# Softmax of each wide pair moved ahead of the last pair's rest, attended products in two banks, border and end reordered

**Trace summary.** How to read it: one execution, slowest core, us unless ns; L and a number is a source line. 1 busy time by engine, 2 the same in 40 slices (tenths; PEclk the granted TensorE clock), 3 DMA queues, 4 the chain that set the end, 5 groups by cost and what they waited for, 6 DMA issues and landing times.

```text
span 272.0 us, 5820 instructions; the slowest of 8 cores (268.4 to 272.0 us)
## 1 busy us (share of the span) xinstructions
PE 250.6 (92%) x2254; PEld 224.6 (83%) x2254; DVE 163.1 (60%) x376; ACT 144.7 (53%) x320; POOL 150.0 (55%) x146
## 2 busy tenths in 40 slices
PE   7889999999998999999998899989998979988796
PEld 7588988999987889999987799769677858777795
DVE  3576545645457455646444775394777885697642
ACT  2177765665672476665666341577076393465331
POOL 2176978887784758777766340675110255169400
PEclk9999999999999999999999999999999999999999
DMA  6966498865775235233444040000030000400001
GB/s 117 236 252 193 128 336 251 255 199 214 234 241 194 63 133 196 95 129 129 154 157 154 0 157 0 0 4 0 13 145 0 2 2 0 154 2 4 0 2 39
DMA packets 8096, 31.17 MB, mean 115 GB/s; under 512 B 898, under 2 KB 1542, under 8 KB 5382
## 3 DMA queue, kind: packets, MB, share of 16 engines
q1 hardware_dynamic: 8064, 30.81, 35.0%
q10 hardware_dynamic: 6, 0.00, 0.0%
HBM read 30.55 MB, written 0.26 MB: 113 GB/s over the span
## 4 chain that ended last, share of the span: by engine, by line
PE 53%; DVE 18%; ACT 7%; issue 7%; POOL 6%; DMA 6%; SPq 1%; ACTq 0%
PE ps L98 8%; PE ps L99 7%; PE ps L100 7%; DMA raw<-in_weights 6%; PE ps L695 6%; POOL w_lo L227 5%; PE ps L344 4%; PE ps L675 3%; PE ps L1224 2%; DVE c_lo L939 2%; ACT c_hi L819 2%; DVE weight L918 2%; PE ps L684 2%; DVE score L1947 2%; PE ps L1215 1%
## 5 line engine op out<-in xcount | busy, mean ns | idle before, releaser
L227 POOL TENSOR_TENSOR w_lo<-raw,w_hi 128x512 fp32r<-128x512 f32 x77 | 99.0, 1301 | 31.9 <-ACT w_hi L221 29.7
L221 ACT ACTIVATE w_hi<-raw 128x512 fp32r<-128x512 f32 x77 | 45.6, 626 | 5.3 <-DMA raw<-in_weights 4.9
L939 DVE SCALAR_TENSOR_TENSOR c_lo<-ps,cols,c_hi 128x256 fp32r<-128x256 f32 x32 | 14.0, 479 | 25.0 <-ACT c_hi L819 25.0
L344 PE MATMUL ps<-ident 128*128 128x128 f32 x206 | 27.6, 279 | 0.0
L98 PE MATMUL ps<-h_hi,w_hi 128*128 128x256 f32 x92 | 26.5, 288 | 0.3 <-DVE h_lo L421 0.3
L100 PE MATMUL ps<-h_hi,w_lo 128*128 128x256 f32 x92 | 25.8, 281 | 0.0
L99 PE MATMUL ps<-h_lo,w_hi 128*128 128x256 f32 x92 | 25.8, 281 | 0.0
L344 PEld LDWEIGHTS ps<-ident 128*128 128x128 f32 x206 | 24.9, 191 | 1.0 <-issue 0.7
L286 POOL TENSOR_TENSOR rstd<-spread,minus_half 128x1 f32<-128x1 f32 x14 | 7.8, 555 | 31.7 <-DVE spread L266 31.7
L819 ACT ACTIVATE c_hi<-ps,cols 128x256 fp32r<-128x256 f32 x32 | 13.5, 471 | 15.8 <-PE ps L695 15.6
L98 PE MATMUL ps<-w_hi,c_hi 128*128 128x256 f32 x64 | 19.2, 300 | 1.8 <-DVE c_lo L939 1.4
(11 more groups left out here) (191 smaller groups left out, 672.1 us busy)
## 6 DMA issues: line engine op xcount, KB each, us to landing
raw<-in_weights SPq DMA_DIRECT2D x21, 1024.0 KB, 5.6
values_raw<-in_value_rows SPq DMA_DIRECT2D x14, 256.0 KB, 6.7
raw<-in_weights SPq DMA_DIRECT2D x8, 256.0 KB, 8.8
row<-in_row SPq DMA_DIRECT2D x1, 512.0 KB, 9.1
row<-in_row SPq DMA_DIRECT2D x1, 384.0 KB, 12.7
row<-in_row SPq DMA_DIRECT2D x1, 288.0 KB, 6.8
ctx_cols<-in_ctx_cols SPq DMA_DIRECT2D x1, 256.0 KB, 3.2
x<-in_x_rows SPq DMA_DIRECT2D x1, 256.0 KB, 6.6
```

The costliest lines, as they stand in the source:

```text
L221: act.activation(core.w[w % RING][0][:, i, :], core.raw[w % RAW][:, i, :], ACT.Copy).then_inc(core.w_hi_done, 1)
L227: engine.tensor_tensor(lo[:, i, :], core.raw[w % RAW][:, i, :], hi[:, i, :].bitcast(F32), ALU.subtract).then_inc(core.apart_done.get((w, i ...
L344: pe.matmul(bank(core, at)[:, 0:P], core.ident[:], core.ident[:], start=True, stop=True)
L939: last = dve.scalar_tensor_tensor(c[s % 2][1][:, h, :], bank(core, BANK_C)[:, h * TOK:(h + 1) * TOK], col(core, "bias_v", s * HP + h), c[s ...
```

**Timings so far.**

| | us |
|---|---|
| time, median of 3 runs (lowest, highest) | 275.23 (274.25, 275.66) |
| the profiled execution, its own time | 273.91 |
| its span on the slowest core, core 2 | 272.0 |
| span of the eight cores | 268.4 to 272.0 |
| PE busy | 250.6 (92%) |
| DVE busy | 163.1 (60%) |
| ACT busy | 144.7 (53%) |
| POOL busy | 150.0 (55%) |
| POOL, low parts of weights (w_lo), 77 times | 99.0, 1.301 each |
| ACT, high parts of weights (w_hi), 77 times | 45.6, 0.626 each |

**Task.**

```python
def _cross_attention(q_in, kv_in, wq, bq, wk, bk, wv, bv, wo, bo, bias_k, bias_v):
    qh = (q_in @ wq + bq).reshape(b, q_len, H, K)
    kh = (kv_in @ wk + bk).reshape(b, t, H, K)
    vh = (kv_in @ wv + bv).reshape(b, t, H, K)
    kh = jnp.concatenate([kh, jnp.broadcast_to(bias_k, (b, 1, H, K))], axis=1)
    vh = jnp.concatenate([vh, jnp.broadcast_to(bias_v, (b, 1, H, K))], axis=1)
    logits = jnp.einsum('bqhk,bthk->bhqt', qh, kh) / scale
    weights = jax.nn.softmax(logits, axis=-1)
    ctx = jnp.einsum('bhqt,bthk->bqhk', weights, vh).reshape(b, q_len, H * K)
    return ctx @ wo + bo

h = _layer_norm(x, ln1_scale, ln1_offset)
x = x + _cross_attention(h, xf_1, ...)
h = _layer_norm(x, ln2_scale, ln2_offset)
x = x + _cross_attention(h, xf_2, ...)
h = _layer_norm(x, ln_mlp_scale, ln_mlp_offset)
x = x + (jax.nn.gelu(h @ w_fc1 + b_fc1, approximate=False) @ w_fc2 + b_fc2)
```

**Change tried.** Per pair, softmax now stands ahead of the rest of attended of the pair before, in the lists of VectorE and ScalarE. The two heads' attended products lie in two banks (the second shares the bank of the turned weights) with a count for each head. The output products go by high parts of both heads first and low parts after them, each with its own wait. At pair 8 both outputs come after the attended products of pair 7, the values of pair 9 are halved around the first tile's turn, keys of pair 10 come between queries and scores, and stay_warm products drop from 10 to 4; keys of pair 9 are taken by ScalarE there. The first queries after a norm, and the first product of each dense layer, use the high columns before the low ones are awaited. At the end the last turn of weights comes ahead of the early work of a later layer, and the output of pair 14 comes after the attended products of pair 15, in the place of 7 stay_warm products. Low parts of weights are made in another order around the borders and the dense layers. Left out below: the tables of the order of parts and the waits that read them, and a small reorder in front of the last dense layer.

```diff
...
@@ -419,6 +429,27 @@
     dve.tensor_copy(core.h[0][:, :, own], core.whole[:, :, own]).then_inc(core.h_hi_done, 1)
     dve.wait_ge(core.h_hi_done, CH * (SPLIT_OF[m] - 1) + t + 1)
     dve.tensor_tensor(core.h[1][:, :, own], core.whole[:, :, own], core.h[0][:, :, own].bitcast(F32), ALU.subtract).then_inc(core.h_lo_done, 1)
+
+
+def high_then_low(core, pe, out, stationary, moving, await_columns_low, last_of_all=True):
+
+    for ch in range(CH):
+        sh, sl = (x[:, ch, :] for x in stationary)
+        pe.matmul(out, sh, moving[0][:, ch, :], start=ch == 0, stop=False)
+        pe.matmul(out, sl, moving[0][:, ch, :], start=False, stop=False)
+    if await_columns_low is not None:
+        pe.wait_ge(*await_columns_low)
+    for ch in range(CH):
+        last = pe.matmul(out, stationary[0][:, ch, :], moving[1][:, ch, :], start=False, stop=ch == CH - 1)
+    return last
+
+
+def await_high_columns(core, pe, m):
+    pe.wait_ge(core.h_hi_done, CH * SPLIT_OF[m])
+
+
+def low_columns(core, m):
+    return core.h_lo_done, CH * (SPLIT_OF[m] + 1)
 
 
 def await_first_tile(core, pe, m):
@@ -516,6 +547,11 @@
 
     scored = bank(core, BANK_S)[:, 0:HP * NT * KEYS].rearrange("p (x k) -> p x k", k=KEYS)
 
+    def attended(h):
+
+        at = h * TOK
+        return bank(core, (BANK_C, BANK_T)[h])[:, at:at + TOK]
+
     def boundary(s):
         return s % PAIRS == 0
 
...
@@ -565,24 +601,36 @@
         split_low_part(core, pool, 1, PARTS - 1)
         split_low_part(core, pool, FIRST, PARTS - 1)
         for s in range(FIRST, ALL_PAIRS):
+            if boundary(s):
+                split_low_part(core, pool, s + 1, 0)
+                shift_values(pool, s + 1)
+                split_low_part(core, pool, s + 1, 2)
+                split_low_part(core, pool, s, 3)
+                for t in range(NT):
+                    invert_tile(core, pool, LN2, t)
+                pool.wait_ge(core.h_lo_done, CH * (SPLIT_OF[TURN_LN2] + 1))
+                split_low_part(core, pool, s + 2, 0)
+                split_low_part(core, pool, s + 1, 1)
+                shift_values(pool, s + 2)
+                split_low_part(core, pool, s + 2, 2)
+                split_low_part(core, pool, s + 1, 3)
+                split_low_part(core, pool, s + 2, 1)
+                split_low_part(core, pool, s + 2, 3)
+                continue
+            if s == PAIRS + 1:
+                pool.wait_ge(weight_done, s)
+                split_low(core, pool, s + 2)
+                continue
             if s + 1 < ALL_PAIRS:
                 shift_values(pool, s + 1)
-            if s == PAIRS + 1:
-                for i in range(1, PARTS):
+            if s == PAIRS - 1:
+                for i in range(PARTS - 1):
                     split_low_part(core, pool, s + 1, i)
-                pool.wait_ge(weight_done, s)
-                split_low(core, pool, s + 2)
             elif s != PAIRS + 2:
                 split_low(core, pool, s + 1)
             if s == PAIRS // 2:
                 pool.wait_ge(core.bias_in, 16)
                 add_bias(core, pool, NT, "bo1")
-            if boundary(s) and s > 0:
-                invert_tile(core, pool, LN2, 0)
-                pool.wait_ge(core.rows_done, NT * GAIN_OF[TURN_LN2] + 1)
-                split_low_part(core, pool, s + 2, 0)
-                invert_tile(core, pool, LN2, 1)
-                pool.wait_ge(core.h_lo_done, CH * (SPLIT_OF[TURN_LN2] + 1))
             if s == PAIRS + 2:
                 add_bias(core, pool, 2 * NT, "bo2")
 
@@ -639,25 +687,33 @@
         await_part(core, pe, s, 1)
         if s > 0:
             pe.wait_ge(q_done, s)
-        if boundary(s) or s == 1:
+        wq = part(core, s, 1, "p (h c d) -> p h c d", h=HP, c=CH)
+        if boundary(s):
+            await_high_columns(core, pe, s // PAIRS)
+            for h in range(HP):
+                last = high_then_low(core, pe, bank(core, BANK_Q)[:, h * TOK:(h + 1) * TOK], [x[:, h] for x in wq], core.h,
+                                     low_columns(core, s // PAIRS) if h == 0 else None)
+            last.then_inc(q_made, 1)
+            return
+        if s == 1:
             await_columns(core, pe, s // PAIRS)
-        wq = part(core, s, 1, "p (h c d) -> p h c d", h=HP, c=CH)
         for h in range(HP):
             for ch in range(CH):
                 last = product(pe, bank(core, BANK_Q)[:, h * TOK:(h + 1) * TOK], [x[:, h, ch, :] for x in wq], [x[:, ch, :] for x in core.h],
                                start=ch == 0, stop=ch == CH - 1)
         last.then_inc(q_made, 1)
 
-    def values(pe, s):
-        await_part(core, pe, s, 2)
-        if s > 0:
+    def values(pe, s, blocks=range(HB)):
+        if 0 in blocks:
+            await_part(core, pe, s, 2)
             pe.wait_ge(v_done, s)
         wv = part(core, s, 2, "p (c n) -> p c n", c=CH)
-        for b in range(HB):
+        for b in blocks:
             for ch in range(CH):
                 last = product(pe, bank(core, BANK_V)[:, b * HP * HD:(b + 1) * HP * HD], [x[:, ch, b * P:(b + 1) * P] for x in core.ctx],
                                [x[:, ch, :] for x in wv], start=ch == 0, stop=ch == CH - 1)
-        last.then_inc(v_made, 1)
+        if HB - 1 in blocks:
+            last.then_inc(v_made, 1)
 
     def scores(pe, s):
         pe.wait_ge(q_done, s + 1)
@@ -680,6 +736,7 @@
         pe.wait_ge(weight_done, s + 1)
         if s > 0:
             pe.wait_ge(t_done, s)
+            pe.wait_ge(c_lo_done, HP * s)
         for h in range(HP):
             last = pe.transpose(bank(core, BANK_T)[:, h * P:(h + 1) * P], weight[:, h, :], core.ident[:])
         last.then_inc(t_made, 1)
@@ -688,25 +745,32 @@
         pe.wait_ge(t_done, s + 1)
         pe.wait_ge(v_done, s + 1)
         if s > 0:
-            pe.wait_ge(c_lo_done, s)
+            pe.wait_ge(c_lo_done, HP * s)
         for h in range(HP):
-            by_sequence = bank(core, BANK_C)[:, h * TOK:(h + 1) * TOK].rearrange("p (a b q) -> p b a q", a=NT, b=HB)
+            by_sequence = attended(h).rearrange("p (a b q) -> p b a q", a=NT, b=HB)
             for b in range(HB):
                 last = pe.matmul(by_sequence[:, b], v[s % 2][:, b, h * HD:(h + 1) * HD],
                                  weight_t[s % 2][:, h, b].rearrange("p a q -> p (a q)"), start=True, stop=True)
-        last.then_inc(c_made, 1)
+            last.then_inc(c_made, 1)
 
     def output(pe, s):
         await_part(core, pe, s, 3)
-        pe.wait_ge(c_lo_done, s + 1)
         if boundary(s) and s > 0:
             pe.wait_ge(core.x_done, NT * (s // PAIRS))
         wo = part(core, s, 3, "p (h n) -> p h n", h=HP)
         first, final = s % PAIRS == 0, s % PAIRS == PAIRS - 1
         for t in range(NT):
+            made = bank(core, BANKS_O0[t])[:, 0:D]
+            high, low = (x[:, :, t * P:(t + 1) * P] for x in c[s % 2])
             for h in range(HP):
-                last = product(pe, bank(core, BANKS_O0[t])[:, 0:D], [x[:, h, t * P:(t + 1) * P] for x in c[s % 2]],
-                               [x[:, h, :] for x in wo], start=first and h == 0, stop=final and h == HP - 1)
+                if t == 0:
+                    pe.wait_ge(c_hi_done, HP * s + h + 1)
+                pe.matmul(made, high[:, h, :], wo[0][:, h, :], start=first and h == 0, stop=False)
+                pe.matmul(made, high[:, h, :], wo[1][:, h, :], start=False, stop=False)
+            for h in range(HP):
+                if t == 0:
+                    pe.wait_ge(c_lo_done, HP * s + h + 1)
+                last = pe.matmul(made, low[:, h, :], wo[0][:, h, :], start=False, stop=final and h == HP - 1)
             if t == 0:
                 last.then_inc(first_o_made, 1)
         last.then_inc(o_made, 1)
@@ -737,26 +801,25 @@
                 queries(pe, s)
                 turn_weights(pe, s - 1)
                 values(pe, s)
+                scores(pe, s)
                 attend(pe, s - 1)
-                scores(pe, s)
                 output(pe, s - 2)
             elif boundary(s):
                 keys(pe, s)
-                output(pe, s - 2)
                 turn_weights(pe, s - 1)
                 values(pe, s)
                 attend(pe, s - 1)
+                output(pe, s - 2)
+                output(pe, s - 1)
                 keys(pe, s + 1)
-                output(pe, s - 1)
-                values(pe, s + 1)
-                stay_warm(core, pe, BANK_T, 2)
+                values(pe, s + 1, (0,))
                 turn_norm_tile(core, pe, TURN_LN2, 0)
-                keys(pe, s + 2)
+                values(pe, s + 1, (1,))
                 await_first_tile(core, pe, TURN_LN2)
                 turn_norm_tile(core, pe, TURN_LN2, 1)
-                stay_warm(core, pe, BANK_T, 5)
+                stay_warm(core, pe, BANK_T, 4)
                 queries(pe, s)
-                stay_warm(core, pe, BANK_T, 3)
+                keys(pe, s + 2)
                 scores(pe, s)
             elif s == PAIRS + 1:
                 queries(pe, s)
```

(136 more changed lines are left out.)

**After the run.** Change in run time: -3.3%.

| | before | after |
|---|---|---|
| median, us (lowest, highest) | 275.2 (274.25, 275.66) | 266.44 (266.16, 266.52) |
| ratio, 95% interval | | 0.9671 (0.9634 to 0.9708) |
| span of the slowest core, us | 272.0 (core 2) | 264.3 (core 4) |
| mean span of the eight cores, us | 269.9 | 262.4 |

The time was forecast at 266.2 us. The spans fell by 7.5 to 7.7 us and the median by 8.8 us. The traced executions took 273.91 and 266.52 us by their own times, 7.4 us apart: that of the kernel before is faster than its median, so 1.3 us of the 8.8 stand in no trace.

What follows compares the result with a forecast made beforehand. A loop of waits, not one engine, was taken to set the wide attentions' pace. 275.2 - 2.5 - 3.5 - 2.9 - 0.7 = 265.6 us, put at 266.2 for waits that take over; range 262.5 to 270.5.

Steps and rivals of the forecast that it cites:

- waits that take over: Whole kernel: allowance for new waits replacing removed ones, lifting the summed 265.6 us to the forecast 266.2 us.
- Pairs: Wide attentions: softmax first readies weights early, so TensorE's 0.3 us wait goes in some nine pairs, 2.5 us.
- Border: Border after pair 7: attended products precede a 1.4 us output, second turn and queries skip low-part waits; 3.5 us.
- End: Last pair: twelve output products and a wait leave the path to the last turn, turned-weights wait covered; 2.9 us.
- Dense layers: Two dense layers: starting on high columns saves the same low part as the queries, 0.7 us.
- The strongest way to a slower kernel: Nine pairs each take 1 us more through ScalarE's in-order waits and the shared bank, 277 us; slower had chance 0.04.

**Why the prediction was right, and where not.**

The time (266.2 us forecast, 266.44 measured) and the sizes of three of its four terms held. That the time agrees within 0.3 us is in part luck: a fall of 9.0 us was forecast and the median fell by 8.8, but in the traces the stages fell by 7.5. One term came to nothing (0.7 us), 1.5 us were given back at a place that the forecast did not name, and against these stand an end that gained 0.6 us more than forecast, the 0.6 us that the forecast had taken off for waits that take over, and 1.3 us between executions that no trace shows.

- **Pairs, 2.5 us forecast: right in size, and only partly in its mechanism.** The step said that the softmax stood behind the rest of the pair before, and that without this only TensorE's own work is left. The two inner stretches of seven pairs fell by 0.9 and 1.4 us, from 7.90 to 7.6 us a pair, and stayed at 7.6 in every variant. The early softmax on the kernel before gives this, and so do the halves by heads with the softmax put back late. By the traces either one shortens the loop below TensorE's 7.6 us.
- **Border, 3.5 us forecast: the size is right (3.2 us), the work that it named is not.** The step said that the turn and attended products of pair 7 go ahead of the output of pair 6, 1.4 us, which then covers the wait for the high part. Scores of pair 7 to the addition fell by 2.1 us, but with that output put back alone the stage is only 0.4 us longer. What left TensorE's path there is another piece of the same size: the keys of pair 9, 1.4 us, which stood between the attended products of pair 7 and its output and now come behind both outputs. With the waits of 0.32 us for the weights and of 0.50 us for the rests, which went too, that makes the 2.1 us; the moved output fills the place of the keys. This is read from the timelines, as no run moved the keys alone. The new list needs the early weights: with the softmax late again the stage is 1.5 us longer, by a wait of 1.64 us. The addition to scores of pair 8 fell by 1.1 us, where 1.7 was counted for the second turn and the covered low part, less 0.3 for low parts that come late: the low part of the keys of pair 10, which GpSimd makes only after the norm, is waited for ahead of the scores (0.4 us).
- **End, 2.9 us forecast: right mechanism, a little too small.** It fell by 3.5 us, 2.7 of them by TensorE's list alone, as putting it back shows. The 7 filler products no longer stand ahead of the last output, and the work that took their place is work that had to be done.
- **Dense layers, 0.7 us forecast: this step failed.** It said that starting on high columns saves the 0.44 us of a low part in each. From the last addition to the first dense product it took 5.9 us both before and after, and from there to the end nothing changed either, so the second dense layer saved nothing that shows. Before, the last low columns were done at 156.1 us, but the filler products between turn and dense layer ran until the dense product started at 156.4, so the low part had been hidden already. After, the high columns are done 0.7 us ahead of that start and the low ones 0.3 us: the filler sets it, and it was left in. No run took it out.
- **What was missed: 1.5 us given back behind the border.** Scores of pair 8 to scores of pair 11 take 17.3 us instead of 15.7. Two causes are shown, one run each. The second head's products share a bank with the turned weights, so the turn of pair 9 waits 0.91 us for the rests, which now stand behind the softmax; with one bank again the stage is 1.0 us shorter. And GpSimd, whose low parts were moved behind the border, works while VectorE makes the weights of pair 8, a step of 0.42 us that then takes 1.51; with GpSimd held back the stage is 1.1 us shorter on five of eight cores; on the other three the same step of pair 10 runs into GpSimd and the stage gains 0.2 us. The kernel before had a pause of GpSimd at that place, which the new list reaches only after the added parts. Both together were not tried.

The main cause of the 8.8 us: weights that are ready early, and TensorE lists at border and end that use them. Each half alone is worth 3 us or so. The early softmax alone took 271.86 us; the new lists with a late softmax took 272.19 us, with waits of 1.64 and 1.68 us ahead of the turns at border and end (and 1.5 us of half clock behind the second on four cores). Together they took 266.44 us. By stages of the slowest cores it is 2.3 us from the inner pairs, 3.2 from the border, 3.5 from the end, and 1.5 given back, 7.5 us in all. The other 1.3 us stand in no trace; within one execution the cores reach pair 4 up to 3.5 us apart. The strongest way to a slower kernel that was named, pairs of 1 us more by new waits on ScalarE and on the shared bank, did not come about: the shared bank is waited for once, not in each pair, since TensorE reaches the turn 1.9 us after the rests are done (64.5 and 66.4 us).

**What to carry to other kernels.**

When a loop of waits is only a little longer than the busiest engine's own work, shortening it anywhere brings just that difference; the rest of the slack is worth something only where the lists at the loop's ends are reordered to use it. Before counting a wait that is taken away, look at what else ends at the same time: filler products placed to bridge a wait can be a floor of their own, as the timeline ahead of the dense layer has it. And a helper engine's work that is moved off one wait lands beside other steps: see which of them share its memory path.

**What the runs showed of the hardware.**

- VectorE's multiplication of two operands in SBUF (128x256) took 0.42 us with GpSimd idle and 1.51 us beside GpSimd's subtractions of 1.27 us each. In another run it met GpSimd's addition of 1.29 us, both starting within 0.05 us: on three cores the multiplication took 1.6 us and the addition 1.29, on five the multiplication 0.42 us and the addition 1.53 to 1.56. The Trainium skill, in SBUF — State Buffer, section "SBUF: two separate sides", states that VectorE's work with two SBUF inputs and GpSimd's reads take a shared pair of ports as an exclusive lock for a whole instruction, and the loser blocks; the traces agree, as one of the two always has its usual time and the other's lengthening (1.09 and 1.2 us, or 0.25 us) is under the length of one instruction of the first.
- The clock of TensorE fell to half (1.2 GHz) on four of eight cores behind a wait of 1.68 us, granted 0.50 from 143 to 145 us on core 2, and cost them 1.5 us; the other four had the same wait and kept 2.4 GHz. The same half rate is what the Trainium skill gives for an idle TensorE (TensorE: Matmul & The Clock Gate, Part 1). Six cores of four runs also took 123.2 or 123.3 us from the last addition to the end where 121.5 or 121.6 is usual, with a granted clock of 0.83 to 0.89 from 240 to 250 us, in code that the runs did not differ in. So the slowest core of eight can hide a gain of 1 us, which the stage times of single cores show.
